# Second layer of a four-layer graph network: one coordinate's four hats multiplied in ahead of the matmul, the other's after it

## The chip, the cores and the metric

The kernel runs on one core of one Trainium2 chip. The metric is the device time of the whole program in microseconds, the median of its runs. All times below are microseconds unless marked ns; "clock" is the share of 2.4 GHz that the chip granted to TensorE, so 0.50 is 1.2 GHz.

## What is computed

Four graph layers follow one another on 100,000 nodes with 16 features and 50,000 edges, each with its own message function. The change is in the second (index 1), which is this:

```
h = max(layernorm(x), 0)
x_j = h[dst]                       # one row of 16 features for each edge
bx = linear_basis(edge_attr_2[:, 0], 4)     # four hats max(0, 1 - |u - c|/dx)
by = linear_basis(edge_attr_2[:, 1], 4)
msg = sum over u, v of bx_u * by_v * (x_j @ W[u, v])      # W: 4 x 4 x 16 x 16
x = x + segment_sum(msg, src)
```

The first layer's message is the row times an edge weight, the third and the fourth contract the row and eight edge attributes with a weight. All four sum the messages by one end of the edge, add them to the nodes, and normalise.

## The kernel before, in words

**Edges in tiles.** Edges are sorted by the node they are summed into (once by `dst`, for layers 0 and 2, and once by `src`, for 1 and 3) and stand in DRAM as 448 tiles of 128 edges, one edge to a partition. The kernel works on groups of G = 8 tiles, so an edge stage is 56 groups, in a ring of four buffers (`rows0` to `rows3`, `rec0` to `rec3`); the loops are `for i in range(ROUNDS)` over 14 rounds and `for k in range(RING)` over 4. Group g = 4 i + k.

**What each engine does in a group of layer 1 (l == 1).** There is no scheduler: each engine runs its own list of instructions in the written order, and semaphores (`e["..."]`) tie them.

- SP (`refill`, L379): loads the record of group g + 4 once DVE's `spread` and ScalarE's `lo` of group g are done; and stores the running sums (`keep_run`, L389) of the group before.
- POOL (`gather`, L485): eight indirect DMAs that fetch 128 rows of 16 features each, into `rows[k]`. It waits for the group's record and until the buffer was taken (`used`).
- ScalarE (`features` L854, `hat_factors` L821 and L825, `partition_of` L834 and L838): copies the transposed rows to SBUF (`featT`), makes the eight hats of each edge (`hats`), and a one-hot like matrix `at_lo` of the node within a block.
- TensorE (`group`): transposes the rows (L651), makes all 16 products of each edge in four matmuls of 512 columns (`product` L623, `late_product` L599), of which two stand in banks of `psK` that the sums use too, then sums the group before over its edges in eight matmuls of 224 columns (`sums_of` L578, each recorded as two), and then runs four matmuls whose result nobody reads (`spin` L550, also two records each).
- VectorE (`messages`, `spread_out`, `run`): the 16 products of hats (L1235, `basis`), a comparison (L1181, `columns`), four multiplications of the products by the hats, read from PSUM (L1242), one sum over 16 (L1247) into `raw`, the message laid out by node column (L1186), and eight steps of a running sum that is cut where a node block ends (L1217), for the group before.

```
V.tensor_reduce(v3(raw[par]), prod..., AX.X, ALU.add)            # L1247: 128 x 2048 -> 128 x 128
spread_out(k); run(i, k, second, third)                           # group(): L1186, then L1217 x8
sp.wait_ge(e["spread"], g + 1); sp.wait_ge(e["lo"], g + 1)        # refill(): before the fetch of g + 4
```

**The stages around it.** POOL sorts the edges by `src` into place (L469) up to the start of layer 1's gathers, under which the node stage of layer 1 runs. After the last running sum of layer 1, SP loads the sums back (L431), VectorE and ScalarE run the node stage of layer 2 (from L1142), and its last store releases the gathers of layer 2. `expand` on ScalarE, after the edge stage of layer 0, builds the block weights `W1`, `W2`, `W3` in SBUF.

Of the kernel before, what the change touches and what calls it, by code (L numbers as in the profile page):

```python
# [4 lines left out]
P = 128  # L5
# [27 lines left out]
G = 8  # L33
GROUPS = T // G
RING = 4
# [38 lines left out]
def build_gnn(nc, x_in, src_in, dst_in, attr2_in, attr8_in, attr8_rev_in, ew_in, w0_in, slw_in, w1_in,  # L74
# [10 lines left out]
    with ctx:  # L85
        def sb(name, shape, dt=f32):
            return ctx.enter_context(nc.sbuf_tensor(name, shape, dt))
# [39 lines left out]
        w1raw = sb("w1raw", [P, 256])  # L127
# [47 lines left out]
        def late(words):  # L175
# [20 lines left out]

        wide = [natS[:, i * 1024:(i + 1) * 1024] for i in range(4)]
# [45 lines left out]
        names = ("taken", "bandT", "bandS", "prod", "used", "preact", "silu", "hats", "hatsraw",  # L243
                 "abs", "lo", "spread", "summed", "run")
        lacks = [("bandT", "bandS", "prod", "used", "preact", "silu", "hats", "hatsraw"),
                 ("taken", "preact", "silu"),
                 ("taken", "preact", "silu", "hats", "hatsraw"),
                 ("taken", "hats", "hatsraw")]
# [77 lines left out]
        def _(sp):  # L326
# [4 lines left out]
            with nc.allow_non_contiguous_dma(reason="the last column of edges and small weights"):  # L331
# [30 lines left out]
                for v in range(8):  # L362
                    band = slice(D * v, D * v + D)
                    load(v3(w1raw[:, :])[band, :, :], w1_in.rearrange("a b i o -> i (a b) o"), weights)
# [70 lines left out]
        def _(pool):  # L435
# [38 lines left out]
            for l in range(4):  # L474
                e = ed[l]
                used = e["bandT" if l else "taken"]
# [46 lines left out]
        def _(pe):  # L523
# [28 lines left out]
            for l in range(4):  # L552
# [3 lines left out]
                if l == 1:  # L556
                    parts = [(0, 32 * m, 32, W1[:, m * 512:(m + 1) * 512]) for m in range(4)]
                elif l == 2:
# [85 lines left out]

                def group(i, k, first=False, second=False):
                    g = i * RING + k
                    if l:
# [8 lines left out]
                    if n == 4:  # L656
# [8 lines left out]
                        if l == 1:  # L665
                            spin(4)
# [73 lines left out]
        def _(act):  # L740
# [73 lines left out]
            def edges(l):  # L814
# [30 lines left out]
                def features(i, k):  # L845

                    act.wait_ge(e["bandT"], i * RING + (k + 1))
                    ps = psT[:, (k % 2) * P:(k % 2 + 1) * P]
# [16 lines left out]
                def group(i, k, started=True):  # L865
                    if l == 2 and k == 0:
                        root_rows(i, k)
                    if l:
# [15 lines left out]
            def expand():  # L884

                act.wait_ge(weights, WEIGHTS)
                for v in range(8):
                    m = rowmask[:, v:v + 1]
                    S.activation(W1[:, v * 256:(v + 1) * 256].rearrange("p (o k) -> p o k", k=D),
                                 w1raw[:, :].rearrange("p (k o) -> p o k", o=D), ACT.Copy, scale=m)  # L890
# [74 lines left out]
        def _(dve):  # L965
# [208 lines left out]
            STEPS = [2, 3, 3, 1]  # L1174

            def edges(l):
# [14 lines left out]
                def run(i, k, first=False, second=False):  # L1191
# [3 lines left out]
                    for t in range(G):  # L1195
                        if l in (1, 2):
# [23 lines left out]

                def messages(i, k):
# [10 lines left out]
                    elif l == 1:  # L1232
                        dve.wait_ge(e["hats"], g + 1)
                        hv = hats[par][:, :].rearrange("p (u c n) -> p u c n", c=2, n=4)
                        own.did(V.tensor_tensor(basis.rearrange("p (u a b) -> p u a b", a=4, b=4),  # L1235
                                                hv[:, :, 0, :, None].to_broadcast([P, G, 4, 4]),
                                                hv[:, :, 1, None, :].to_broadcast([P, G, 4, 4]), ALU.mult))
# [64 lines left out]

                for k in range(RING):
                    group(0, k, k == 0, k == 1, k == 2)
# [106 lines left out]
```

## Time and profile before

| | us |
|---|---|
| median of 3 runs | 4100.09 (4098.22 to 4101.16) |
| the profiled execution, its own time | 4101.11 |
| its span in the trace | 4099.4 |
| busy: DVE / POOL / PE / ACT | 2887.3 / 2740.2 / 2193.6 / 1186.5 |
| mean granted TensorE clock | 0.758 |

The busy time adds all instructions of an engine over the span, and the span holds nine stages with different limits; which engine ends last in the edge stage of layer 1 has to be read there. In rows of the timeline the columns are start, duration of the merged piece, engine, line, operation, output and input, count, and in brackets the idle time of the engine before it with what ended it. A row of the windows has the stretch, its length, the busy time of PE, PE's weight loads, DVE, ACT and POOL with their instructions, then the granted clock, the share of the DMA engines and GB/s. In rows by line, the two numbers behind the first bar are the sum in us and the mean of one in ns.

### The profile page before, as it was taken

The numbers are of one execution on the slowest core, as the hardware profiler recorded it, in microseconds if no ns is written. First come the engines' busy times: TensorE is split into PE (matmuls) and PEld (weight loads), VectorE is DVE, ScalarE is ACT, GpSimd is POOL, SyncE is SP. The second block draws the span as 40 slices with busy tenths as digits, with TensorE's granted clock in tenths as the row PEclk, the third lists the DMA queues.
The fourth block names the chain that finished last, engine by engine and source line by source line (L and its number), as shares of the span: only waits on it lengthen the run. The fifth ranks groups of instructions, "written<-read, shape, count | busy, mean of one in ns | idle before, by whom it ended". The sixth has DMA issues, their size and how long they took to land.

```text
span 4099.4 us, 32233 instructions
## 1 busy us (share of the span) xinstructions
PE 2193.6 (54%) x9228; PEld 1618.4 (39%) x9228; DVE 2887.3 (70%) x4333; ACT 1186.5 (29%) x2974; POOL 2740.2 (67%) x2799
## 2 busy tenths in 40 slices
PE   1200027878710000888888027677614666668998
PEld 1100027767610000566566015555513455544554
DVE  8894026666563000899999779999877888877898
ACT  1000013333340000444444235555413344430111
POOL 3777777777777777776664037777705777755776
PEclk7555569999955555788888558888856888889999
DMA  6001013333551000233334323333552333451110
GB/s 186 9 18 62 8 33 114 106 105 106 98 127 41 5 5 7 75 96 97 92 92 98 102 68 105 106 106 111 95 136 80 105 102 102 111 92 34 36 36 27
DMA packets 198742, 321.41 MB, mean 78 GB/s; under 512 B 83898, under 2 KB 165802, under 8 KB 191907
## 3 DMA queue, kind: packets, MB, share of 16 engines
q1 hardware_dynamic: 111056, 265.61, 18.8%
q0 software_dynamic: 82368, 21.64, 9.0%
q10 hardware_dynamic: 5140, 32.09, 2.1%
q8 instruction: 74, 1.21, 0.1%
q14 instruction: 104, 0.85, 0.1%
HBM read 66.90 MB, written 252.21 MB: 78 GB/s over the span
## 4 chain that ended last, share of the span: by engine, by line
POOL 52%; issue 20%; DVE 18%; PE 7%; DMA 2%; SPq 1%; ACT 0%; POOLq 0%; DVEq 0%
POOL rows L485 31%; POOL edges_by_dst L469 9%; POOL edges_by_src L469 9%; PE psX L726 5%; DVE work L1217 5%; DVE natD L1242 3%; DVE psX L1247 3%; POOL natD L516 1%; DMA rows<-table,rec 1%; DVE h L1094 1%; DVE natS L1356 1%; DVE psX L1091 1%; POOL x L512 1%; POOL x L504 1%; PE psK L706 1%
## 5 line engine op out<-in xcount | busy, mean ns | idle before, releaser
L485 POOL DMA_INDIRECT rows<-table,rec x1792 | 1693.6, 945 | 901.9 <-issue 534.4
L578 PE MATMUL psK<-work 128*128 128x224 f32 x2688 | 701.1, 422 | 457.2 <-DVE work L1186 291.5
L578 PEld LDWEIGHTS psK<-work 128*128 128x128 f32 x2688 | 611.4, 234 | 562.3 <-issue 522.2
L834 ACT ACTIVATE work<-iota,rec 128x128 f32<-128x128 f32 x1792 | 546.0, 391 | 575.8 <-PE psK L578 357.8
L1217 DVE SCALAR_TENSOR_TENSOR work<-work,keep,psK 128x224 f32<-128x224 f32 x1344 | 601.2, 447 | 60.6 <-PE psK L578 14.6
L469 POOL DMA_INDIRECT edges_by_dst<-natD,pos x391 | 374.6, 958 | 183.8 <-issue 127.0
L651 PE MATMUL psX<-ident,rows 128*128 128x128 f32 x168 | 52.2, 311 | 781.6 <-DMA rows<-table,rec 781.6
L469 POOL DMA_INDIRECT edges_by_src<-natS,pos x391 | 374.4, 957 | 128.3 <-issue 128.3
L1186 DVE TENSOR_TENSOR work<-at_hi,psX 128x1792 f32<-128x1792 f32 x224 | 452.4, 2020 | 6.2 <-ACT psX L876 0.4
L550 PE MATMUL psX<-keep,ident 128*128 128x256 f32 x1548 | 372.6, 388 | 0.0
L726 PE MATMUL psX<-natD,work 112*128 112x512 f32 (+1 forms) x896 | 350.0, 544 | 25.1 <-DMA work<-scan_by_column 17.2
L651 PEld LDWEIGHTS psX<-ident,rows 128*128 128x128 f32 x168 | 24.8, 147 | 796.8 <-issue 497.6
L516 POOL TENSOR_TENSOR natD<-natS 128x512 f32<-128x512 f32 x196 | 244.5, 1266 | 129.6 <-DVE natS L1356 129.6
L854 ACT ACTIVATE natD<-psX 128x128 f32<-128x128 f32 x112 | 31.0, 277 | 1016.9 <-PE psX L651 1016.9
L550 PEld LDWEIGHTS psX<-keep,ident 128*128 128x128 f32 x1548 | 305.3, 197 | 37.5 <-issue 1.5
L1226 DVE TENSOR_TENSOR psX<-rows,rec 128x128 f32<-128x128 f32 x56 | 17.1, 305 | 427.9 <-DMA rows<-table,rec 427.9
L572 PEld LDWEIGHTS psK<-work 128*112 128x112 f32 x1792 | 259.8, 221 | 73.8 <-DVE work L1186 42.2
L1235 DVE TENSOR_TENSOR natD<-hats 128x128 f32<-128x128 f32 x56 | 15.9, 284 | 381.5 <-ACT hats L825 381.5
L572 PE MATMUL psK<-work 128*112 128x128 f32 x1792 | 271.1, 323 | 12.1 <-DVE work L1186 12.0
L1356 DVE TENSOR_TENSOR natS<-psX,h 128x1024 f32<-128x1024 f32 x196 | 238.9, 1219 | 44.3 <-PE psX L726 44.3
L838 ACT ACTIVATE work<-work,one 128x1024 f32<-128x1024 f32 x224 | 257.2, 1148 | 7.3
L1210 DVE SCALAR_TENSOR_TENSOR natS<-natS,keep,psK 112x256 f32<-112x256 f32 x448 | 215.3, 481 | 55.2 <-PE psK L572 34.6
(151 smaller groups left out, 2916.6 us busy)
## 6 DMA issues: line engine op xcount, KB each, us to landing
scan<-work SPq DMA_DIRECT2D x168, 896.0 KB
scan_by_column<-natS SPq DMA_DIRECT2D x56, 896.0 KB
rows<-table,rec POOLq DMA_INDIRECT x1792
table<-h ACTq DMA_DIRECT2D x28, 896.0 KB, 3.6
work<-scan SPq DMA_DIRECT2D x168, 112.0 KB, 2.0
rec<-edges_by_dst SPq DMA_DIRECT2D x112, 84.0 KB, 1.9
work<-scan_by_column SPq DMA_DIRECT2D x56, 112.0 KB, 2.0
edges_by_dst<-natD,pos POOLq DMA_INDIRECT x391
```

Of the source, the lines that this page charges most:

```text
L469: pool.indirect_dma_start(out=rec_by[s].ap(), out_offset=bass.IndirectOffsetOnAxis(ap=pos[s][0:n, u:u + 1], axis=0), in_=nat[0:n, u * F:(u ...
L485: pool.indirect_dma_start(out=rows[k][:, u * D:(u + 1) * D], out_offset=None, in_=table.ap(), in_offset=bass.IndirectOffsetOnAxis(ap=rec[k ...
L516: nc.gpsimd.tensor_tensor(hf, w[:, :, :, 0:8], w[:, :, :, 8:16], ALU.add).then_inc(up["half"], 1)
L550: nc.tensor.matmul(psT[:, 256:512], ident[:, :], keep[0][:, 0:256], start=True, stop=True)
L572: k = nc.tensor.matmul(psK[0:HB, o:o + P], spread[par][:, t * BW + half * HB:t * BW + (half + 1) * HB], at_lo[par][:, t * P:(t + 1) * P], ...
L578: nc.tensor.matmul(psK[:, o:o + BW], at_lo[par][:, t * P:(t + 1) * P], spread[par][:, t * BW:(t + 1) * BW], start=True, stop=True)\
L726: k = nc.tensor.matmul(psQ[q % 2][:, o:o + wide_by * 256], sums_in[c % 2][:, m // 7 * P:(m // 7 + 1) * P], W4[0:HB, m % 7 * 256:(m % 7 + w ...
L834: a = S.activation(at_lo[par][:, t * P:(t + 1) * P], iota1[:, :], ACT.Abs, bias=field(l, k, LO[ORDER[l]])[:, t, :])
L838: S.activation(at_lo[par], at_lo[par], ACT.Relu, scale=-1.0, bias=one[:, :]).then_inc(e["lo"], 1)
L1186: V.tensor_tensor(spread[par].rearrange("p (u c f) -> p u c f", c=BC, f=D), v3(at_hi[par][:, :], BC)[:, :, :, None].to_broadcast([P, G, BC ...
L1217: V.scalar_tensor_tensor(acc[par][:, t * BW:(t + 1) * BW], was, keep[s][:, bass.ds(q * G + t, 1)], psK[:, o:o + BW], ALU.mult, ALU.add).th ...
L1356: V.tensor_tensor(products(q)[0], psQ[q % 2].rearrange("p (u k i) -> p u k i", k=D, i=D), v3(h[:, bass.ds(c * CW + 64 * q, 64)])[:, :, Non ...
```

## The change

TensorE no longer makes 16 products of an edge and leaves the weighting to VectorE. VectorE first multiplies each edge's row by the four hats of the second coordinate (`outer_rows`, 16 x 4 = 64 values an edge, for the group after the present one). TensorE transposes these in four blocks of 128, ScalarE copies all 512 columns to SBUF, and four matmuls of 128 columns with a block-diagonal `W1` sum over features and second hat at once. They leave 64 values an edge, which VectorE multiplies by the four hats of the first coordinate and sums over four. All products now fit one PSUM bank (`psP[0]`). The `spin` of this layer goes with the rewritten branch. The hats of group g + 1 are made ahead of the partition matrix of group g, and POOL's permission to refill `rows` comes from `outer` instead of `bandT`.

```diff
-                used = e["bandT" if l else "taken"]
+                used = e[("taken", "outer", "bandT", "bandT")[l]]
...
-                if l == 1:
-                    parts = [(0, 32 * m, 32, W1[:, m * 512:(m + 1) * 512]) for m in range(4)]
-                elif l == 2:
+                if l == 2:
...
+                def outer_products(g):
+
+                    pe.wait_ge(e["outer"], g + 1)
+                    for m in range(4):
+                        a = nc.tensor.transpose(psT[:, m * P:(m + 1) * P], outer[:, m * P:(m + 1) * P], ident[:, :])
+                    a.then_inc(e["bandT"], 1)
+                    pe.wait_ge(e["bandS"], g + 1)
+                    if g:
+                        pe.wait_ge(e["used"], g)
+                    for m in range(4):
+                        a = nc.tensor.matmul(psP[0][:, m * P:(m + 1) * P], outerT[:, m * P:(m + 1) * P], W1[:, 0:P],
+                                             start=True, stop=True)
+                    a.then_inc(e["prod"], 1)
...
-                        if l == 1:
-                            spin(4)
...
+                    if l == 1:
+                        S.activation(outerT, psT, ACT.Copy).then_inc(e["bandS"], 1)
+                        return
...
+                    if l == 1 and i * RING + (k + 1) < GROUPS:
+
+                        i1, k1 = divmod(i * RING + (k + 1), RING)
+                        act.wait_ge(rec_in[k1], i1 * 16 + (PAST_REC[l] + 16))
+                        hat_factors(i1, k1)
                     act.wait_ge(rec_in[k], i * 16 + (PAST_REC[l] + 16))
-                    if l == 1:
-                        hat_factors(i, k)
...
+                def outer_rows(g):
+
+                    i, k = divmod(g, RING)
+                    dve.wait_ge(e["hats"], g + 1)
+                    dve.wait_ge(gath[k], i * GATHERED + (PAST_GATHERED[l] + GATHERED))
+                    V.tensor_tensor(outer.rearrange("p (u b i) -> p u b i", b=4, i=D),
+                                    v3(rows[k][:, :])[:, :, None, :].to_broadcast([P, G, 4, D]),
+                                    hat_of(k, 1)[:, :, :, None].to_broadcast([P, G, 4, D]), ALU.mult)\
+                        .then_inc(e["outer"], 1)
...
                         columns(i, k)
-                        own.settle()
-                        for m in range(4):
-                            dve.wait_ge(e["prod"], g * 4 + (m + 1))
-                            V.tensor_tensor(prod[:, m * 512:(m + 1) * 512].rearrange("p (u o k) -> p u o k", o=D, k=D),
-                                            product_at[m].rearrange("p (u o k) -> p u o k", o=D, k=D),
-                                            v3(basis)[:, 2 * m:2 * m + 2, None, :].to_broadcast([P, 2, D, D]),
-                                            ALU.mult).then_inc(e["used"], 1)
-                        dve.wait_ge(e["used"], g * 4 + 4)
-                        own.did(V.tensor_reduce(v3(raw[par]), prod.rearrange("p (u o k) -> p u o k", o=D, k=D),
+                        dve.wait_ge(e["prod"], g + 1)
+                        V.tensor_tensor(prod[:, 0:512].rearrange("p (u o a) -> p u o a", o=D, a=4),
+                                        psP[0].rearrange("p (u o a) -> p u o a", o=D, a=4),
+                                        hat_of(k, 0)[:, :, None, :].to_broadcast([P, G, D, 4]), ALU.mult)\
+                            .then_inc(e["used"], 1)
+                        dve.wait_ge(e["used"], g + 1)
+                        own.did(V.tensor_reduce(v3(raw[par]), prod[:, 0:512].rearrange("p (u o a) -> p u o a", o=D, a=4),
                                                 AX.X, ALU.add))
+                        if g + 1 < GROUPS:
+                            outer_rows(g + 1)
```

In `expand`, eight masked copies of a 128 x 256 weight become four copies of 64 partitions, and the eight loads of `w1raw` bring a quarter of the bytes each.

The written order on VectorE, in one group of the middle of layer 1. Before (natD is the tile that holds `basis` and `prod`, later also `outer`; psX and psK are the two halves of PSUM):

```order
L1235 TENSOR_TENSOR natD<-hats 128x128 [waits e1_hats]
L1181 TENSOR_TENSOR at_hi<-iota,rec 128x112 [waits rec0]
L1242 TENSOR_TENSOR natD<-psX,natD 128x512 [waits e1_prod,dve_step]
L1242 TENSOR_TENSOR natD<-psX,natD 128x512 [waits e1_prod]
L1242 TENSOR_TENSOR natD<-psK,natD 128x512 [waits e1_prod] x2
L1247 TENSOR_REDUCE psX<-natD 128x128 [waits e1_used]
L1186 TENSOR_TENSOR work<-at_hi,psX 128x1792 [waits dve_step]
L1217 SCALAR_TENSOR_TENSOR work<-work,keep,psK 128x224 [waits e1_run,out1,e1_summed]
L1217 SCALAR_TENSOR_TENSOR work<-work,keep,psK 128x224 [waits e1_run] x7
```

The same place in the changed kernel, from the multiplication of group g (L1274) on; L1255 is the product of rows and hats of group g + 1, L1212 the former L1186, L1243 the former L1217, L1207 the former L1181:

```order
L1274 TENSOR_TENSOR natD<-psX,hats 128x512 [waits e1_prod]
L1279 TENSOR_REDUCE psX<-natD 128x128 [waits e1_used]
L1255 TENSOR_TENSOR natD<-rows,hats 128x512 [waits gath1,e1_hats]
L1212 TENSOR_TENSOR work<-at_hi,psX 128x1792 [waits dve_step]
L1243 SCALAR_TENSOR_TENSOR work<-work,keep,psK 128x224 [waits e1_run,out1,e1_summed]
L1243 SCALAR_TENSOR_TENSOR work<-work,keep,psK 128x224 [waits e1_run] x3
L1243 SCALAR_TENSOR_TENSOR work<-work,keep,psK 128x224 [waits e1_run,e1_summed]
L1243 SCALAR_TENSOR_TENSOR work<-work,keep,psK 128x224 [waits e1_run] x3
L1207 TENSOR_TENSOR at_hi<-iota,rec 128x112 [waits rec1]
```

The wait for the gathered rows now stands on VectorE, between the sum over four and the laying out of group g.

TensorE in the same group, in the changed kernel; L649 are the transposes, L655 the products, L578 the sums of the group before:

```order
L649 MATMUL psX<-ident,natD 128x128 [waits e1_outer]
L649 MATMUL psX<-ident,natD 128x128 x3
L655 MATMUL psX<-natD 128x128 [waits e1_used,e1_bandS]
L655 MATMUL psX<-natD 128x128 x3
L578 MATMUL psK<-work 128x224 [waits e1_run,e1_lo,e1_spread]
L578 MATMUL psK<-work 128x224 x3
L578 MATMUL psK<-work 128x224 [waits e1_run]
L578 MATMUL psK<-work 128x224 x3
```

Before, this place held L651 once, two L623, two L599, eight L578 and four L550; the sums now wait for the running sum in two halves and for nothing of the products.

## Rows read from the trace of the kernel before

**Rows 1.** Windows: first gather to last running sum of layers 1 to 3
```profile
1631.60:2269.50 637.90, 541.72 (x1850) 378.52 (x1850) 598.57 (x896) 275.46 (x840) 422.94 (x448) 0.81 0.33 90
2412.10:3003.50 591.40, 404.45 (x1890) 323.93 (x1890) 522.65 (x1009) 302.84 (x783) 423.38 (x448) 0.83 0.40 100
3099.90:3687.90 588.00, 374.80 (x2072) 288.77 (x2072) 472.32 (x727) 227.28 (x617) 423.58 (x448) 0.82 0.41 98
```
**Rows 2.** Source L485 in layers 1 and 3: min/median/max ns, first to last start
```profile
L485 POOL DMA_INDIRECT rows<-table,rec x448: 938/944/1016, 1631.6 to 2230.1; - x150
  DMA rec<-edges_by_src: 53.5, 34
...
L485 POOL DMA_INDIRECT rows<-table,rec x448: 940/944/1086, 3099.9 to 3658.8; - x150
```
**Rows 3.** Timeline, one group in the middle of layer 1, VectorE
```profile
2019.44 0.28 DVE L1235 TENSOR_TENSOR natD<-hats 128x128 f32<-128x128 f32 x1
2019.64 0.27 DVE L1181 TENSOR_TENSOR at_hi<-iota,rec 128x112 f32<-128x112 f32 x1
2019.95 1.29 DVE L1242 TENSOR_TENSOR natD<-psX,natD 128x512 f32<-128x512 f32 x2
2021.15 1.28 DVE L1242 TENSOR_TENSOR natD<-psK,natD 128x512 f32<-128x512 f32 x2
2022.47 2.29 DVE L1247 TENSOR_REDUCE psX<-natD 128x128 f32<-128x2048 f32 x1
2024.80 2.02 DVE L1186 TENSOR_TENSOR work<-at_hi,psX 128x1792 f32<-128x1792 f32 x1
2026.73 3.83 DVE L1217 SCALAR_TENSOR_TENSOR work<-work,keep,psK 128x224 f32<-128x224 f32 x8
2030.47 0.28 DVE L1235 TENSOR_TENSOR natD<-hats 128x128 f32<-128x128 f32 x1
```
**Rows 4.** Groups of instructions by line, 3120 to 3620 (50 groups of layer 3)
```profile
L1275 DVE TENSOR_REDUCE natD<-natD 128x128 f32<-128x1024 f32 x50 | 61.0, 1220 | 1.7
L572 PE MATMUL psK<-work 128*112 128x128 f32 x1600 | 239.7, 321 | 7.1 <-DVE work L1186 7.1
L623 PE MATMUL psX<-natD 64*128 64x512 f32 x200 | 76.4, 848 | 18.3 <-ACT natD L854 18.3
```
**Rows 5.** Timeline, TensorE and ScalarE pieces that give durations at both clock levels
```profile
2026.11 0.27 PE L651 MATMUL psX<-ident,rows 128*128 128x128 f32 x1
...
3611.00 0.47 PE L651 MATMUL psX<-ident,rows 128*128 128x128 f32 x1 [4.47 <-DMA rows<-table,rec]
1130.00 3.33 PE L578 MATMUL psK<-work 128*128 128x224 f32 x8 [5.65 <-DVE work L1217]
...
2026.41 0.28 ACT L854 ACTIVATE natD<-psX 128x128 f32<-128x128 f32 x1 [5.97 <-PE psX L651]
1169.62 1.76 ACT L774 ACTIVATE psK<-h,slw 128x1792 f32<-128x1792 f32 x1 [2.09 <-DVE x L1114]
```
**Rows 6.** Timeline, the end of layer 3's gathers and sums, and SP's first load after
```profile
3658.77 0.94 POOL L485 DMA_INDIRECT rows<-table,rec  x1 [0.30 <-issue]
3668.63 0.33 PE L651 MATMUL psX<-ident,rows 128*128 128x128 f32 x1 [2.35 <-DMA rows<-table,rec]
3685.85 2.03 DVE L1210 SCALAR_TENSOR_TENSOR natS<-natS,keep,psK 112x256 f32<-112x256 f32 x4 [0.94 <-PE psK L572]
3693.35 6.86 SPq L431 DMA_DIRECT2D work<-scan_by_column  x7
```
**Rows 7.** Timeline, the end of layer 1's edge stage
```profile
2256.53 2.02 DVE L1186 TENSOR_TENSOR work<-at_hi,psX 128x1792 f32<-128x1792 f32 x1
2265.60 3.83 DVE L1217 SCALAR_TENSOR_TENSOR work<-work,keep,psK 128x224 f32<-128x224 f32 x8 [3.30 <-PE psK L578]
2273.81 56.35 SPq L431 DMA_DIRECT2D work<-scan  x45
```
**Rows 8.** VectorE additions with two SBUF inputs in layer 2, by line, 2450 to 2950
```profile
L1301 DVE TENSOR_TENSOR x<-x,bias 128x256 f32<-128x256 f32 (+1 forms) x49 | 19.4, 396 | 1.7
```

More of the change, by code:

```diff
@@ L126, in build_gnn @@
         bias16 = sb("bias16", [P, D])
-        w1raw = sb("w1raw", [P, 256])
+        w1raw = sb("w1raw", [P, 4 * D])
         w3raw = sb("w3raw", [P, P])
@@ L195, in build_gnn @@
         small2 = natS[:, 4096:4096 + 4 * CH]
+        outer, outerT = prod[:, 1024:1536], prod[:, 1536:2048]
         wide = [natS[:, i * 1024:(i + 1) * 1024] for i in range(4)]
@@ L241, in build_gnn @@
         dve_step = sem("dve_step")
-        names = ("taken", "bandT", "bandS", "prod", "used", "preact", "silu", "hats", "hatsraw",
+        names = ("taken", "outer", "bandT", "bandS", "prod", "used", "preact", "silu", "hats", "hatsraw",
                  "abs", "lo", "spread", "summed", "run")
-        lacks = [("bandT", "bandS", "prod", "used", "preact", "silu", "hats", "hatsraw"),
+        lacks = [("outer", "bandT", "bandS", "prod", "used", "preact", "silu", "hats", "hatsraw"),
                  ("taken", "preact", "silu"),
-                 ("taken", "preact", "silu", "hats", "hatsraw"),
-                 ("taken", "hats", "hatsraw")]
+                 ("taken", "outer", "preact", "silu", "hats", "hatsraw"),
+                 ("taken", "outer", "hats", "hatsraw")]
         ed = [{n: sem(f"e{l}_{n}") for n in names if n not in lacks[l]} for l in range(4)]
@@ L363, in _ @@
                     band = slice(D * v, D * v + D)
-                    load(v3(w1raw[:, :])[band, :, :], w1_in.rearrange("a b i o -> i (a b) o"), weights)
+                    load(v3(w1raw[:, :])[band, :, :], w1_in[:, v % 4, :, :].rearrange("a i o -> i a o"), weights)
                     load(w3raw[band, :], Wmsg_in.rearrange("i j h -> i (j h)"), weights)
@@ L867, in group @@
                         root_rows(i, k)
+                    if l == 1 and i == 0 and k == 0:
+                        act.wait_ge(rec_in[k], PAST_REC[l] + 16)
+                        hat_factors(0, 0)
                     if l:
                         features(i, k)
+                    if l == 1 and i * RING + (k + 1) < GROUPS:
+                        i1, k1 = divmod(i * RING + (k + 1), RING)
+                        act.wait_ge(rec_in[k1], i1 * 16 + (PAST_REC[l] + 16))
+                        hat_factors(i1, k1)
                     act.wait_ge(rec_in[k], i * 16 + (PAST_REC[l] + 16))
-                    if l == 1:
-                        hat_factors(i, k)
                     partition_of(i, k, started)
@@ L886, in expand @@
                 act.wait_ge(weights, WEIGHTS)
+                for b in range(2):
+                    half, other = slice(64 * b, 64 * b + 64), slice(64 - 64 * b, 128 - 64 * b)
+                    S.activation(W1[half, half].rearrange("p (o a) -> p o a", a=4),
+                                 w1raw[half, :].rearrange("p (a o) -> p o a", o=D), ACT.Copy)
+                    S.activation(W1[half, other], w1raw[half, :], ACT.Copy, scale=0.0)
                 for v in range(8):
                     m = rowmask[:, v:v + 1]
-                    S.activation(W1[:, v * 256:(v + 1) * 256].rearrange("p (o k) -> p o k", k=D),
-                                 w1raw[:, :].rearrange("p (k o) -> p o k", o=D), ACT.Copy, scale=m)
                     S.activation(W3[:, v * P:(v + 1) * P].rearrange("p (h j) -> p h j", j=T2),
@@ L1172, in nodes_twice @@
                 own.close()
-            STEPS = [2, 3, 3, 1]
+            STEPS = [2, 2, 3, 1]
             def edges(l):
@@ L1195, in run @@
                     for t in range(G):
-                        if l in (1, 2):
+                        if l == 2:
                             if t == 0:
@@ L1219, in run, with hat_of @@
                                                ALU.mult, ALU.add).then_inc(e["run"], 1)
+                def hat_of(k, coordinate):
+                    return hats[k % 2][:, :].rearrange("p (u c n) -> p u c n", c=2, n=4)[:, :, coordinate, :]
+                def outer_rows(g):
[6 more added lines that the diff above has]
+                        .then_inc(e["outer"], 1)
                 def messages(i, k):
@@ L1301, in root @@
                     V.tensor_tensor(v3(xs), v3(xs), bias16[:, None, :].to_broadcast([P, nb * 8, D]), ALU.add)
+                if l == 1:
+                    outer_rows(0)
                 for k in range(RING):
```

9 lines of the change are left out of this document (3 added, 6 removed).

## The prediction

> **What bounds the kernel now.** I first cut the trace into the edge stages, because the change acts in one of them. The windows [rows 1] show three of them, 56 groups each: layer 1 takes 637.9 us, layer 2 591.4 and layer 3 588.0. In layer 1 VectorE is busy for 598.57 of 637.90, the highest share of any engine in any stage; in layer 3 it has 472.32 of 588.00. The gathers' source view says who waits [rows 2]: in layer 3 POOL goes from its first gather to its last in 558.9 us and waits for no record, in layer 1 the same 448 gathers take 598.5, and 53.5 us of that are 34 waits for a record. A record is fetched only after VectorE's `spread`, so this is POOL held back by VectorE. One group on VectorE's timeline [rows 3] closes the case: from 2019.44 to 2030.47, 11.03 us, piece joins piece without a wait. The layer has two speeds in it: VectorE's 11.03 us a group, and POOL's, 558.9 x 8 / 447 = 10.00 us a group.
>
> **What the change does to VectorE.** Removed from each group [rows 3]: L1235 (0.28), four multiplications of 512 (1.29 + 1.28) and the sum over 2048 (2.29), 5.14 us. Added:
> - a multiplication of 512 from PSUM by hats: the same shape as one L1242, half of 1.29 = 0.65;
> - a sum of 512 elements into 128. The trace has 2048 into 128 (2.29) and 1024 into 128 (1.22 [rows 4]); the line through both gives 1.22 - 1.07 / 2 = 0.69. Bounds: 0.65, as a multiplication of as many elements, and 1.22;
> - the product of rows and hats, 512 elements, both inputs in SBUF. The nearest rows are L1235 (128 elements, 0.28) and L1301 (256, mean 0.396 [rows 8]); 0.116 for 128 more gives 0.63, a multiplication from PSUM 0.65. I take 0.65, bounds 0.6 and 0.8.
>
> Added 1.99, removed 5.14, so VectorE needs 11.03 - 3.15 = 7.9 us a group. That is below POOL's 10.00. **POOL becomes the bound**, and of the 3.15 only 11.03 - 10.00 = 1.03 a group can be had; the other 2.1 become a wait of VectorE for the gathered rows.
>
> **Is anything else in the way?** I go through one group in the new steady state, in times after the rows of group g land:
> - VectorE: outer product of g to 0.65, `spread` of g-1 to 2.7, running sum of g-2 to 6.5, comparison to 6.7, multiplication and sum of g to 8.1, then idle to 10.0.
> - TensorE and ScalarE between the outer product and the multiplication: four transposes of 0.27, a copy of 512 columns on ScalarE, four matmuls of 128 columns, taken at 0.27 each like the transposes. The copy lies between 0.28 for 128 columns and 1.76 for 1792 [rows 5]: 0.28 + 1.48 x 384 / 1664 = 0.62. Together 2.8, so the products are there at 3.5 and are wanted at 6.7. This chain costs nothing as long as `spread` and running sum (2.02 + 3.83 [rows 3]) cover it; without them it would cost its 2.8. At the slow clock (0.47 a transpose [rows 5]) it is 4.4 and still covered.
> - The wait for rows now stands ahead of `spread` of the group before, which releases the record of g+3. That fetch starts at 2.7 and POOL wants it when the two groups in between are issued, some 18 us later. The waits of [rows 2] should go.
> - ScalarE's own list grows by 0.62 - 0.28 a group on an engine that is busy for 275 of 638 us [rows 1]: nothing. The hats of g+1 are made one group early and are ready long before the rows land.
> - `expand`, the weight loads and the node stage of layer 1 lie beside POOL's sorting DMAs, which run up to the layer's first gather; what they save is worth nothing. If that cover were gone they would still only be shorter.
>
> **The spins.** TensorE loses four matmuls a group that only kept it busy. Before, it was busy for 541.72 / 56 = 9.7 us a group at a granted clock of 0.81; after, I get 8 x 0.27 for transposes and products and, at the upper level, half of 2 x 3.33 [rows 5] for the sums, about 5.5 of 10. The stage that shows what this does is layer 3 [rows 4]: per group 4.79 + 1.53 for its two large terms, no spin, the same gathers with their period of 10.00, and a granted clock of 0.82 [rows 1], hardly less than with spins. So I expect a mean clock near 0.8 and no cost. The Trainium skill speaks against it (TensorE: Matmul & The Clock Gate, section HAM oscillation): a matmul loop with waits between its bursts is throttled again and again. By that the stage would run at the lower of the two levels, which is the third rival below; layer 3's row shows both levels in a mixture, and its groups did not get longer.
>
> **The sum.** Before, from POOL's first gather to the end of the last running sum: 1631.6 [rows 2] to 2265.60 + 3.83 = 2269.43 [rows 7], 637.8 us. After:
> - first to last gather: 558.9, as in layer 3 [rows 2];
> - last gather to landed: 3668.63 - 3658.77 = 9.9. This is long because the last tiles of every stage are padding, which I take from layer 3, whose edges have the same order [rows 6];
> - outer product of the last group 0.65, `spread` 2.02, running sum 3.83, comparison, multiplication and sum 0.27 + 0.65 + 0.69: 8.1;
> - from the last `spread` to the end as before, 2269.43 - 2256.53 = 12.9 [rows 7].
>
> Together 589.8, **48.0 less**. Against it, SP's first load after the stage comes 3693.35 - 3687.88 = 5.5 after the last sum in layer 3 [rows 6] and 4.4 in layer 1 now [rows 7]; the end of the stage will look like layer 3's, so I add 1.1. The node stage of layer 2 and everything behind it are a chain without slack to this one and move up by the whole amount. The profiled execution took 4101.1, so 4101.1 - 46.9 = 4054.2; the median of the runs shown is 1.0 lower than it, which makes **4053 us**. The forecast's own spread is the landing (7 to 13), the ends of the sums (TensorE at either level, 3 us) and SP's load: 4046 to 4062.
>
> **The rivals.**
> 1. *POOL slows down.* The new product of rows and hats has both inputs in SBUF and runs beside POOL's gathers; were POOL held for all of its 0.65 us, its period would be 10.65 and the time 4053 + 0.65 x 56 = 4089. The Trainium skill (GPSIMD Engine Reference, its table of specifications) says that GpSimd shares its SBUF interfaces with VectorE and contends with VectorE instructions that have two SBUF inputs. For it: the length of the instruction. Against it: layer 2 has one of 0.396 in each group beside L1181 [rows 8], 0.67 in all, more than layer 3, and its stage is 3.4 us longer for all reasons together, 0.06 a group [rows 1]. Chance 0.06.
> 2. *Something small remains*, waits for records or a TensorE half a group late, and the period is 10.3 to 10.5 in place of 10.0: 4053 + 0.4 x 56 = 4075. For it: VectorE has 2.1 us of slack and four engines must keep it. Against it: layer 3 keeps 10.00 with VectorE at 8.4 a group [rows 1]. Chance 0.09.
> 3. *The other side: TensorE at 1.2 GHz becomes the bound.* Without spins the clock stays at the lower level through the stage. Then eight transposes and products of 0.47, a copy of 0.62 between them during which TensorE stands, some 0.2 of handovers and two halves of sums at 3.33 [rows 5] make 3.76 + 0.82 + 6.66 = 11.24 us a group, in one strict order, against 11.03 now: 56 x 0.21 = 12 us slower than before, 4112. It decides from the point where TensorE's list takes over 11.03; at the mixture of layer 3 it takes about 7. For it: the spins were taken out. Against it: layer 3's clock of 0.82 without any. Chance 0.05.
> 4. *The chain is not covered*: VectorE finds no product when it gets there and waits for all 2.8 us, 7.9 + 2.8 = 10.7 a group, or 10.9 with the handovers; 56 x 0.9 gives 4103, no change. The order written down, `spread` and running sum in between, speaks against it. Chance 0.03.
>
> That the multiplications are not removed can be excluded: VectorE's written order has one of 512 where four stood.
>
> **How the numbers follow.** The forecast has what is left, 0.77. The range takes the forecast's own spread with 2 us below it for a shorter start, 4044, and reaches up through rival 2, whose period may be 10.5 and more, to 4084; outside lie rivals 1, 3 and 4, with 0.14, and some 0.04 below. A measurement of this kernel can tell some 0.2%, 8 us, from no change. Faster by more than that: the forecast and rivals 1 and 2, 0.92. Within it: rival 4, 0.03. Slower: rival 3, 0.05.
>
> **What would show it.** Right: the gathers of layer 1 from first to last in about 559 us with no wait for a record; groups 10.0 apart; VectorE waiting some 2 us a group for gathered rows; new pieces of 0.65, 0.69 and 0.65; a granted clock near 0.8; the stage 590 long. Wrong: VectorE's wait ends with TensorE (rival 4 or 3; clock 0.5 tells which), gathers more than 1.25 apart (1), waits for records (2), or a time outside 4044 to 4084.

## The result

The changed kernel takes 4059.05 us (median of 6 runs, 4055.81 to 4062.04), beside 4098.57 for the kernel before (median of 6 runs, 4096.96 to 4101.16): ratio 0.9903, 95% interval 0.9891 to 0.9916, so 40 us less, 34 to 45 by the interval. Forecast were 4053 and a range of 4044 to 4084. The profiled execution took 4052.83, with a span of 4051.1.

### The profile page after: what moved, and what is told of

Same layout as the page of the kernel before. It is cut to its first block, busy times and chain, and to the rows that moved or that the text cites. A ratio compares the mean times of both kernels' runs of the same rounds, so it can differ in the third digit from the quotient of the medians.

```text
span 4051.1 us, 31611 instructions
## 1 busy us (share of the span) xinstructions
PE 2032.8 (50%) x8948; PEld 1553.2 (38%) x8948; DVE 2714.0 (67%) x4165; ACT 1200.8 (30%) x2970; POOL 2743.6 (68%) x2799
## 4 chain that ended last, share of the span: by engine, by line
POOL 63%; issue 21%; DVE 7%; PE 7%; DMA 2%; SPq 1%; ACT 0%; POOLq 0%; DVEq 0%
POOL rows L487 42%; POOL edges_by_dst L471 9%; POOL edges_by_src L471 9%; PE psX L740 5%; POOL natD L518 1%; DMA rows<-table,rec 1%; DVE h L1120 1%; DVE natS L1392 1%; DVE psX L1117 1%; POOL x L514 1%; POOL x L506 1%; PE psK L720 1%; DVE work L1243 0%; SPq L432 0%; SPq L433 0%
## 5 line engine op out<-in xcount | busy, mean ns | idle before, releaser
L578 PE MATMUL psK<-work 128*128 128x224 f32 x2688 | 670.1, 407 | 460.3 <-DVE work L1212 291.0
L578 PEld LDWEIGHTS psK<-work 128*128 128x128 f32 x2688 | 584.9, 225 | 520.7 <-issue 487.0
L1243 DVE SCALAR_TENSOR_TENSOR work<-work,keep,psK 128x224 f32<-128x224 f32 x1344 | 601.0, 447 | 57.6 <-PE psK L578 7.6
L1212 DVE TENSOR_TENSOR work<-at_hi,psX 128x1792 f32<-128x1792 f32 x224 | 451.9, 2017 | 4.3 <-ACT psX L899 0.4
L1255 DVE TENSOR_TENSOR natD<-rows,hats 128x512 f32<-128x512 f32 x56 | 38.9, 695 | 507.8 <-DMA rows<-table,rec 507.7
L649 PE MATMUL psX<-ident,natD 128*128 128x128 f32 x224 | 41.4, 313 | 607.6 <-DVE natD L1255 607.6
L552 PE MATMUL psX<-keep,ident 128*128 128x256 f32 x1100 | 271.3, 396 | 0.0
L1392 DVE TENSOR_TENSOR natS<-psX,h 128x1024 f32<-128x1024 f32 x196 | 238.8, 1218 | 44.3 <-PE psX L740 44.3
L649 PEld LDWEIGHTS psX<-ident,natD 128*128 128x128 f32 x224 | 26.8, 155 | 625.8 <-issue 497.6
L740 PEld LDWEIGHTS psX<-natD,work 112*128 112x128 f32 x896 | 165.6, 191 | 179.3 <-issue 95.0
L552 PEld LDWEIGHTS psX<-keep,ident 128*128 128x128 f32 x1100 | 223.1, 203 | 28.5
```

What stands on the lines that cost most here:

```text
L552: nc.tensor.matmul(psT[:, 256:512], ident[:, :], keep[0][:, 0:256], start=True, stop=True)
L578: nc.tensor.matmul(psK[:, o:o + BW], at_lo[par][:, t * P:(t + 1) * P], spread[par][:, t * BW:(t + 1) * BW], start=True, stop=True)\
L740: k = nc.tensor.matmul(psQ[q % 2][:, o:o + wide_by * 256], sums_in[c % 2][:, m // 7 * P:(m // 7 + 1) * P], W4[0:HB, m % 7 * 256:(m % 7 + w ...
L1212: V.tensor_tensor(spread[par].rearrange("p (u c f) -> p u c f", c=BC, f=D), v3(at_hi[par][:, :], BC)[:, :, :, None].to_broadcast([P, G, BC ...
L1243: V.scalar_tensor_tensor(acc[par][:, t * BW:(t + 1) * BW], was, keep[s][:, bass.ds(q * G + t, 1)], psK[:, o:o + BW], ALU.mult, ALU.add).th ...
L1392: V.tensor_tensor(products(q)[0], psQ[q % 2].rearrange("p (u k i) -> p u k i", k=D, i=D), v3(h[:, bass.ds(c * CW + 64 * q, 64)])[:, :, Non ...
```

## The profile after

The windows of the edge stage of layer 1, from its first gather to the end of its last running sum, in the changed kernel (columns as before):

```profile
1633.60:2226.80 593.20, 377.80 (x1570) 314.40 (x1570) 425.96 (x728) 292.82 (x837) 425.77 (x448) 0.80 0.38 97
```

The stage is 593.2 us long, where [rows 1] show 637.9. VectorE's busy time fell from 598.6 to 426.0, 172.6 us or 3.08 a group (3.15 were forecast), and TensorE is busy for 378 us at a granted clock of 0.80, with no spins. The source view of the gathers in the same stage:

```profile
L487 POOL DMA_INDIRECT rows<-table,rec x448: 940/944/1418, 1633.6 to 2194.7; - x150
  issue: 136.2, 447
  DMA rec<-edges_by_src: 3.7, 1
...
  DVE natD L1255: 507.7, 55
```

The 34 waits for records of [rows 2] are down to the one that starts the stage, and now it is VectorE that waits for gathered rows, 55 times. The rows by wait (us in total, times, the longest) divide these waits, and show how often VectorE waited for products:

```profile
DVE natD L1255 <- DMA rows<-table,rec: 507.7, 55, 377.4
DVE natD L1274 <- PE psX L655: 5.7, 2, 3.8
```

The 377.4 us are VectorE's idle time before the first group, most of it ahead of this stage; the other 54 waits add up to 130.3 us, 2.4 us each, where the forecast had 2.1. The first to the last gather take 561.1 us. One group on the timeline, VectorE, TensorE and ScalarE, with one of POOL's gathers:

```profile
1902.45 0.69 DVE L1274 TENSOR_TENSOR natD<-psX,hats 128x512 f32<-128x512 f32 x1
1903.17 0.69 DVE L1279 TENSOR_REDUCE psX<-natD 128x128 f32<-128x512 f32 x1
1906.80 0.94 POOL L487 DMA_INDIRECT rows<-table,rec  x1 [0.30 <-issue]
1907.01 0.69 DVE L1255 TENSOR_TENSOR natD<-rows,hats 128x512 f32<-128x512 f32 x1 [3.15 <-DMA rows<-table,rec]
1907.62 2.01 DVE L1212 TENSOR_TENSOR work<-at_hi,psX 128x1792 f32<-128x1792 f32 x1
1907.75 1.11 PE L649 MATMUL psX<-ident,natD 128*128 128x128 f32 x4 [3.57 <-DVE natD L1255]
1908.91 0.60 ACT L863 ACTIVATE natD<-psX 128x512 f32<-128x512 f32 x1 [6.24 <-PE psX L649]
1909.55 3.89 DVE L1243 SCALAR_TENSOR_TENSOR work<-work,keep,psK 128x224 f32<-128x224 f32 x8
1909.56 2.07 PE L655 MATMUL psX<-natD 128*128 128x128 f32 x8 [0.69 <-ACT natD L863]
1913.54 0.69 DVE L1274 TENSOR_TENSOR natD<-psX,hats 128x512 f32<-128x512 f32 x1
```

These answer to [rows 3]: four multiplications and a sum over 2048 have become three pieces of 0.69, and the products are there at 1911.63, 1.9 us ahead of the multiplication at 1913.54. The idle 3.15 us is VectorE's slack in this group. The end of the stage, which answers to [rows 6, 7]:

```profile
2194.67 0.94 POOL L487 DMA_INDIRECT rows<-table,rec  x1 [0.30 <-issue]
2208.97 0.69 DVE L1255 TENSOR_TENSOR natD<-rows,hats 128x512 f32<-128x512 f32 x1 [2.98 <-DMA rows<-table,rec]
2218.89 7.92 DVE L1243 SCALAR_TENSOR_TENSOR work<-work,keep,psK 128x224 f32<-128x224 f32 x16
2231.18 0.36 SPq L433 DMA_DIRECT2D work<-scan  x1
```

The last gathered rows land 14.3 us after the last gather starts; the sums end 17.8 us later, at 2226.81, and SP's first load follows after 4.4 us.

## The experiments

Open after this: why the runs save 40 us and not 47, whether POOL really is the bound, whether the cover of the chain over TensorE matters, and what the spins were worth. All ratios are to the kernel before in the same set of runs. "Gathers" below is the time from the start of the first gather of layer 1 to the start of the last, "long" the number of its 448 gathers (224 in e6) that the timeline prints above 0.96 us, and "excess" what these long ones take above 0.94 us, in sum.

| kernel | median us | ratio, 95% | gathers us | long, excess us |
|---|---|---|---|---|
| changed (first) | 4059.05 | 0.9903, 0.9891 to 0.9916 | 561.1 | 14, 3.1 |
| e1 changed | 4055.95 | 0.9905, 0.9889 to 0.992 | 566.1 | 24, 7.5 |
| e2 spins back | 4051.09 | 0.9896, 0.9881 to 0.9912 | 562.9 | 18, 4.9 |
| e3 hats in PSUM | 4046.89 | 0.9884, 0.9869 to 0.9899 | 558.5 | 7, 0.6 |
| e4 before, no spins | 4095.39 | 1.0004, 0.9995 to 1.0013 | 596.1 | 2, 0.1 |
| e5 product moved back | 4116.81 | 1.005, 1.0034 to 1.0067 | 616.7 | 6, 0.9 |
| e6 half the gathers | 3913.54 | 0.9553, 0.9537 to 0.9569 | 420.9 | 30, 3.3 |
| e7 product made twice | 4057.98 | 0.9911, 0.9895 to 0.9928 | 572.8 | 45, 14.9 |
| e8 hats in PSUM, spins | 4043.78 | 0.9875, 0.9859 to 0.9892 | 558.2 | 3, 0.2 |
| e9 changed | 4050.80 | 0.9891, 0.9873 to 0.9909 | 563.2 | 19, 5.3 |
| e10 hats in PSUM | 4046.78 | 0.9875, 0.9857 to 0.9893 | 558.4 | 5, 0.4 |
| e11 hats in PSUM, spins | 4044.99 | 0.9873, 0.9855 to 0.989 | 558.3 | 3, 0.2 |
| e12 spins back | 4053.85 | 0.9894, 0.9876 to 0.9912 | 566.9 | 27, 9.2 |

e1 to e4 ran in one set, e5 to e8 in a second and e9 to e12 in a third. In each row in which POOL sets the pace (all but e4, e5 and e6), the gathers less the excess are 557.7 to 558.6 us: the long gathers are all that tells these rows apart.

**The changed kernel again (e1).** No edit.

> The changed kernel once more, to have a second profile and more runs beside the same runs of before. Theory (POOL sets the period of layer 1): ratio 0.990 +- 0.001, gathers of layer 1 from first to last in 559 to 562 us, no wait for records but the first. The open part is that the runs shown save 40 us and not the 47 that were predicted, while the one profile saves 48: if this is the spread of the landing of the last gathers, the last gather of layer 1 lands anywhere from 9 to 16 us after its issue and the stages of layers 2 and 3 vary too.

The ratio is as expected, and the last rows land 10.0 us after the last gather's start, within the 9 to 16. But the gathers took 566.1 us where 559 to 562 were expected, 5.0 more than in the first profile, of the same code. The timeline of this run shows where:

```profile
1653.23 0.94 POOL L487 DMA_INDIRECT rows<-table,rec  x1 [0.31 <-issue]
1654.40 0.69 DVE L1255 TENSOR_TENSOR natD<-rows,hats 128x512 f32<-128x512 f32 x1 [4.33 <-DMA rows<-table,rec]
1654.48 1.43 POOL L487 DMA_INDIRECT rows<-table,rec  x1 [0.30 <-issue]
...
1675.80 0.69 DVE L1255 TENSOR_TENSOR natD<-rows,hats 128x512 f32<-128x512 f32 x1 [2.87 <-DMA rows<-table,rec]
1676.21 1.10 POOL L487 DMA_INDIRECT rows<-table,rec  x1 [0.31 <-issue]
```

The gather that starts at 1654.48 takes 1.43 us where its neighbour takes 0.94, and it starts while the product of rows and hats (L1255) runs. It ends at 1655.91, 0.82 us after that product's end at 1655.09. The one at 1676.21 ends at 1677.31, again 0.82 after the end of its product (1675.80 + 0.69). Leaving out the two at the very start of the stage, all long gathers of this run stand beside such a product; of the 56 products, 22 meet a gather that way. (In the first profile of the changed kernel it is 13.) So this looks like rival 1 of the prediction, in part. The next experiment takes away what the rival names, the second input in SBUF.

**The hats read from PSUM (e3).** One more ScalarE instruction a group writes the hats to a free PSUM bank too, so the product has one input in SBUF in place of two:

```diff
                     act.wait_ge(e["hatsraw"], i * RING + (k + 1))
+                    S.activation(psP[1][:, (k % 2) * 64:(k % 2) * 64 + 64], hats[k % 2][:, :], ACT.Relu, scale=-1.0,
+                                 bias=one[:, :])
...
-                    return hats[k % 2][:, :].rearrange("p (u c n) -> p u c n", c=2, n=4)[:, :, coordinate, :]
+                    at = psP[1][:, (k % 2) * 64:(k % 2) * 64 + 64] if coordinate else hats[k % 2][:, :]
+                    return at.rearrange("p (u c n) -> p u c n", c=2, n=4)[:, :, coordinate, :]
```

> The changed kernel with the hats for the product of rows and hats read from PSUM (one more ScalarE instruction a group), so that this product has only one SBUF input. If such products hold POOL's gathers (rival 1): gathers of layer 1 shorter by up to 2 us and fewer of them above 960 ns, and 2 to 7 us faster than the changed kernel. If not: the same time within 2 us.

The source view of the gathers of layer 1 in this kernel:

```profile
L487 POOL DMA_INDIRECT rows<-table,rec x448: 940/944/1047, 1631.3 to 2189.9; - x150
```

No gather takes over 1.05 us any more, and the whole row of gathers takes 558.5 us, as in layer 3 before. The time is 9 us below e1, more than the 2 to 7 expected, and the gathers are 7.6 us shorter in place of up to 2. It could be that the products merely fall between the gathers now. They do not: 19 gathers of this run start 0.05 to 0.57 us after the start of a product, and none of the 19 takes over 0.95 us. Two pairs of rows show it, first a product (L1258) with such a gather, then the comparison (L1209), which still has both inputs in SBUF:

```profile
1673.78 0.69 DVE L1258 TENSOR_TENSOR natD<-rows,psX 128x512 f32<-128x512 f32 x1 [3.27 <-DMA rows<-table,rec]
1673.86 0.94 POOL L487 DMA_INDIRECT rows<-table,rec  x1 [0.30 <-issue]
...
1708.76 0.27 DVE L1209 TENSOR_TENSOR at_hi<-iota,rec 128x112 f32<-128x112 f32 x1
1708.80 1.04 POOL L487 DMA_INDIRECT rows<-table,rec  x1 [0.30 <-issue]
```

The second gather ends at 1709.84, once more 0.81 us after the end of the VectorE instruction (1709.03). Five of the seven long gathers that are left are of this kind; the other two are the first of the stage. The second time, beside the changed kernel of the same set:

> The changed kernel a third time, beside the three variants on one chip. Ratio to before 0.9895 to 0.991; gathers of layer 1 in 561 to 567 us with 14 to 24 of them above 960 ns. A product that meets a gather's start costs up to 0.5 us, and which groups meet one changes from run to run: that would be the spread of 4056 to 4062 seen in the runs of this kernel.

> The hats for the product read from PSUM, second time. If one SBUF input is what frees the gathers: 558 to 559 us for the gathers of layer 1, ratio 0.988 to 0.989, 5 to 9 us below the changed kernel of the same call.

e10 has 558.4 us of gathers against 563.2 in e9, as expected, and 4046.78 against 4050.80, 4 us less where 5 to 9 were expected (20 gathers start 0.05 to 0.57 us after a product's start, none over 0.95 us). In the profiles the finding is clean: 561.1, 566.1 and 563.2 us with both inputs in SBUF, 558.5 and 558.4 with one, and the stage is 593.9 and 592.9 us long in e1 and e9, 588.4 and 586.6 in e3 and e10. In the times the intervals of the ratios overlap, though no run of e3 or e10 is as slow as the fastest of the changed kernel beside it (4048.78 against 4053.36, 4048.47 against 4049.58); 4 to 9 us is the size, no closer. The ratios of e9, 0.9891, and of e10, 0.9875, lie just below the ranges that were expected for them.

**The product made twice (e7).** A first product goes to a part of `prod` that nobody reads:

```diff
+                    V.tensor_tensor(prod[:, 512:1024].rearrange("p (u b i) -> p u b i", b=4, i=D),
+                                    v3(rows[k][:, :])[:, :, None, :].to_broadcast([P, G, 4, D]),
+                                    hat_of(k, 1)[:, :, :, None].to_broadcast([P, G, 4, D]), ALU.mult)
```

> The changed kernel with the product of rows and hats made twice (the first into a part of prod that nobody reads), 1.3 us a group with two SBUF inputs. VectorE has 2.1 us of slack, so its own time is no cost. If a gather that starts beside such an instruction is held until it ends, as the long gathers of the changed kernel show (1.36 to 1.46 us, each beside an outer product): nearly every group has such a gather, 0.3 to 0.65 us each, and the layer is 10 to 30 us longer than in the changed kernel, ratio 0.993 to 0.998, with over 40 gathers above 960 ns. If the hold has another cause: ratio 0.990 and some 20 long gathers.

```profile
L487 POOL DMA_INDIRECT rows<-table,rec x448: 940/944/1455, 1631.1 to 2203.9; - x150
```

The profile shows it: 45 long gathers, 572.8 us from first to last, 14.3 more than in e3 and 6.7 to 11.7 more than in the three profiles of the changed kernel. The excess, 14.9 us against 0.6 in e3, accounts for these 14.3. The longest is no longer than before (1.455 us): a gather is held by one of the two products, not by the pair. The time did not follow as expected: 0.9911 lies outside 0.993 to 0.998, and its interval holds the ratio of the changed kernel. The stage of the profile is 600.9 us long, 12.5 more than in e3, and 0.9911 - 0.9884 = 0.0027 is 11 us, which fits; it is only 7 to 8 us longer than in the changed kernel, where 10 to 30 were expected, and that difference is too small for these runs.

**Half the gathers (e6).** Four of the eight gathers of each group of layer 1 are left out, with the counts that the later waits expect; half of the messages of that layer are then made from rows that stood in the buffers, so the output is not the right one.

```diff
-                    for u in range(G):
+                    for u in range(0, G, 2 if l == 1 else 1):
```

> The changed kernel with only four of the eight gathers of each group of layer 1 (the other four tiles keep the rows that stood in the buffer). If POOL sets the period: POOL needs 5 us a group, the next bound is VectorE with 7.9 to 8.2, the layer is about 105 us shorter, 3950, ratio 0.964. If something else holds the layer at 10 us (TensorE at the lower clock, the record loads): ratio near 0.990.

```profile
1850.68 0.94 POOL L488 DMA_INDIRECT rows<-table,rec  x1 [3.16 <-DMA rec<-edges_by_src]
1853.27 0.69 DVE L1280 TENSOR_REDUCE psX<-natD 128x128 f32<-128x512 f32 x1
1853.88 0.68 DVE L1256 TENSOR_TENSOR natD<-rows,hats 128x512 f32<-128x512 f32 x1
1854.47 2.01 DVE L1213 TENSOR_TENSOR work<-at_hi,psX 128x1792 f32<-128x1792 f32 x1
1861.72 0.68 DVE L1256 TENSOR_TENSOR natD<-rows,hats 128x512 f32<-128x512 f32 x1
```

With fewer gathers the stage is VectorE's again: no wait ahead of L1256, POOL waits 3.16 us for a record, and the period is 1861.72 - 1853.88 = 7.84 us. This is VectorE's need in the changed kernel, forecast as 7.9, and it shows that POOL's gathers, and nothing else, held the stage at 10. Of TensorE it shows this only at the clock of this run: with its work closer together it was granted 0.92 in this stage, against 0.80 in the changed kernel. That TensorE does not bound at 0.80 is shown by the changed kernel itself, where VectorE waits for products twice, 5.7 us in all. The kernel is 36 us faster than expected: the stage is 453.2 us long (1631.3 to 2084.55), 140 less than in the changed kernel, of which 56 x (10.0 - 7.84) = 121 come from the period. The other 19 lie in the held gathers and at the two ends of the stage (the first group needs 5 us of gathers in place of 10, and POOL is far enough ahead that VectorE does not wait for the last rows); how they divide is not shown.

**The product moved back (e5).** `outer_rows(g + 1)` is called after `run` in place of before `spread_out`:

```diff
-                        if g + 1 < GROUPS:
-                            outer_rows(g + 1)
...
                         run(i, k, second, third)
+                    if l == 1 and i * RING + (k + 1) < GROUPS:
+                        outer_rows(i * RING + (k + 1))
```

> The changed kernel with the product of rows and hats of group g+1 moved behind the running sum of the group, so that nothing covers the chain from it over TensorE, ScalarE and TensorE to the multiplication. If the cover was what made this chain free (rival 4): VectorE waits 2.6 to 4.2 us a group for products, the period of layer 1 is 10.5 to 11.5 us, and the kernel is 25 to 80 us slower than the changed one, ratio to before 0.997 to 1.010. If the chain never mattered: ratio 0.990.

```profile
L1255 DVE TENSOR_TENSOR natD<-rows,hats x56: 684/684/752, 1642.1 to 2272.0; 128x512 f32<-128x512 f32 x56
...
1905.91 0.68 DVE L1255 TENSOR_TENSOR natD<-rows,hats 128x512 f32<-128x512 f32 x1
1906.51 0.27 DVE L1207 TENSOR_TENSOR at_hi<-iota,rec 128x112 f32<-128x112 f32 x1
1910.11 0.69 DVE L1274 TENSOR_TENSOR natD<-psX,hats 128x512 f32<-128x512 f32 x1 [3.33 <-PE psX L655]
1910.83 0.69 DVE L1279 TENSOR_REDUCE psX<-natD 128x128 f32<-128x512 f32 x1
1911.56 2.02 DVE L1212 TENSOR_TENSOR work<-at_hi,psX 128x1792 f32<-128x1792 f32 x1
```

VectorE now waits 3.33 us for the products, and POOL waits for records again (39 times, 72.7 us). The 56 products start 629.9 us apart from first to last, 11.45 us a group. The kernel is slower than the one before, ratio 1.005: all of the change's gain and more hangs on where one instruction stands. This is rival 4, which the written order kept from happening; the prediction had put it at 10.9 us a group and no change, too little by half a microsecond a group.

**The spins (e4, e2, e12; e8, e11 with the hats in PSUM).** e4 takes them out of the kernel before; e2 and e12 put four behind the sums of the changed kernel, e8 and e11 do so with e3's edit:

```diff
                         for half in range(2):
                             sums(i, k, half, second)
                             if l == 0:
                                 spin(4 + 2 * half)
+                        if l == 1:
+                            spin(4, psP[1])
```

(`spin` takes a second argument for where its result goes; e8 and e11 leave it in `psT`, since the hats stand in `psP[1]`.)

> The kernel before with only the spins of layer 1 left out. VectorE bounds the layer at 11.03 us a group and its products are there early, so this should be the same as before, ratio 0.999 to 1.001, with a granted clock of 0.7 to 0.8. If the spins were worth their place: slower, since the products in PSUM would come late at 1.2 GHz; 0.5 us a group would be 28 us, 1.007.

```profile
1631.30:2268.60 637.30, 509.28 (x1402) 322.90 (x1402) 598.25 (x896) 275.42 (x840) 422.70 (x448) 0.73 0.32 90
```

The stage of the kernel before keeps its 637 us at a clock of 0.73 in place of 0.81: the spins were worth nothing there, as expected.

> The changed kernel with the four idle matmuls a group put back behind the sums of layer 1. If taking the spins out cost nothing: same time as the changed kernel within 2 us, ratio to before 0.990, with a granted clock in the layer of 0.85 to 0.93 in place of 0.80. If the missing 7 us come from TensorE's lower clock: 3 to 7 us faster than the changed kernel, 0.9885. If TensorE were the bound: slower.

> Spins without the hats in PSUM, second time. If the 5 us of the first time were their own gain: again 3 to 5 us below the changed kernel of the same call. If they were chance: within 2 us of it.

e2 was 4.9 us faster than e1, which by itself would have spoken for a cost of the lower clock; but e12 was 3.1 us slower than e9, which neither of its two expectations had, so no gain of the spins shows in the changed kernel. The clock of e2's stage was 0.88, that of e12's 0.86. What differs between these profiles is again how many gathers are long (18 against 24 in the first pair, 27 against 19 in the second), which moves the gathers by 3.2 us down and 3.7 us up.

> Both edits that gained something: the hats for the product read from PSUM, and four idle matmuls a group put back. If the gain of the spins (5 us in the run before) is one of its own, the time is 4042, ratio 0.987. If it was only a shift of when the product meets the gathers, nothing is left of it once the product has one SBUF input: the same as with the hats in PSUM alone, 0.9884 +- 0.001.

> Hats in PSUM and spins, second time. If spins have a gain of their own: again some 3 us below the variant without them of the same call. If not: within 2 us of it.

With the hats in PSUM and spins, 4043.78 and 4044.99 are the fastest times of the study. In the third set, e11 is 1.8 us below the hats in PSUM alone (4046.78), within the 2 us that were called nothing, with intervals that overlap almost fully. e8 has no such partner in its set, and its ratio of 0.9875 lies between the two expectations, 0.987 and 0.9884, and within the 0.001 of the second. Whether the spins add these 2 us stays open; that both variants beat the kernel before by 1.2% and the changed one by some 4 to 9 us is shown.

## Why the prediction was right, and where a term was off

- *What bounds the layer before, and what after*: right. Before, VectorE; after, POOL with 10.0 us a group. e6 shows it from the other side, with 7.84 us once POOL is out of the way.
- *VectorE's new cost*: three terms of 0.65, 0.69 and 0.65 measured 0.69 each on the timeline (from its start to that of the next instruction the product of rows and hats takes 0.61, the multiplication 0.72), and the group 7.84 against 7.9.
- *First to last gather, 558.9 "as in layer 3"*: this term was too small. It measured 561.1, 566.1 and 563.2, 2 to 7 us more. The cause is the mechanism of rival 1, shown by e3 and e10 (558.5 and 558.4 without it) and e7 (572.8 with twice of it). The rival had the mechanism and not the size: it let every product hold POOL for its full length, 36 us; in fact only a gather whose start falls into a product is held, and 13 to 22 products of 56 met one at up to 0.5 us each. The measured hold allows an estimate: a start is held from 0.05 to 0.57 us after the product's start, out of the 1.25 us from one gather to the next, so if the two fell together by chance 23 products of 56 would meet one at 0.26 us on average, 6 us in all; the three profiles have an excess of 3.1 to 7.5. The argument against it took the length of layer 2's stage as a sign that no hold takes place there. The trace of the kernel before has it:

```profile
2433.30 0.42 DVE L1301 TENSOR_TENSOR x<-x,bias 128x256 f32<-128x256 f32 x1
2433.36 1.18 POOL L485 DMA_INDIRECT rows<-table,rec  x1 [0.30 <-issue]
```

  Six gathers of that layer are held by L1301 or L1181, 0.6 us in sum, too little to be seen in the length of a stage: these instructions take 0.42 and 0.27 us, so a start falls into them less often and is held for less.
- *Landing of the last rows, 9.9*: measured 14.3, 10.0 and 10.9 in the three profiles. That the late landing has to do with the padding at the end of the edge list is not tested, and its cause stays open.
- *From there to the end of the sums, 8.1 + 12.9 = 21.0*: measured 17.8, 17.8 and 18.9; the forecast had taken over the 3.30 us that VectorE waited for the last sums [rows 7], and most of it is gone. *SP's load, 5.5 after the end*: measured 4.4, as before, so the 1.1 us added there were not due.
- *The stage in sum*: forecast 589.8, measured 593.2, 593.9 and 592.9, a saving of 44 to 45 us in place of 48.0. The difference is made by the gathers (+2 to +7) and the landing (0 to +4), less the end (-2 to -3): that the sum came out within 4 us is in part luck, as these misses have opposite signs.
- *The spins and the clock*: right. 0.80 was granted without spins where "near 0.8" was expected, and it cost nothing: products were 1.9 us early even in the group shown, whose four transposes took 1.11 us where those of other groups took 0.66. The Trainium skill's rule (TensorE: Matmul & The Clock Gate, section HAM oscillation), by which a loop of matmul bursts with waits between them is throttled again and again, agrees with this mixture of both levels.
- *The chain over TensorE and ScalarE*: right. 5.7 us, in the first two groups, are all that VectorE waited for products; e5 shows what the cover is worth.
- *The time*: the runs of the changed kernel saved 39.5, 38.7 and 44.3 us in three sets, the stage 44 to 45, and 47 were forecast. What follows the stage took 1830.0 us in the profile before and 1824.3, 1829.3 and 1824.2 in the three after, 1823.0 in e4, whose code behind this stage is that of the kernel before, and 1820.1 in e2. So 5 to 10 us of the difference of two single executions are not the change's, and 39.5 and 44 are not to be told apart.

## What to carry to other kernels

When a change takes work from a busy engine, the saving ends where the next engine's own period begins; read that period in a stage where that engine already sets the pace. Put work for the next step ahead of the long instructions of this one, so that the way over other engines is covered: here that place decides between 1% faster and 0.5% slower. And beside a POOL that issues indirect DMAs without a break, give VectorE's longer instructions at most one SBUF input where a PSUM bank is free; here that was worth 4 to 9 us of 4055.

## What the hardware showed that was not expected

A product on VectorE with two inputs in SBUF holds a POOL indirect DMA whose start falls into it: the gather then ends 0.82 us after the product, and takes up to 1.46 us in place of 0.94. In e1 this begins with gathers that start 0.05 us after the product; one that starts 0.04 us after it is not held, nor is one that started 0.21 us ahead (1906.80, 0.94 us, in the group shown). The same 0.81 to 0.82 us stand behind the comparison of e3 (0.27 us) and L1301 in the kernel before (0.42 us), so the hold goes by the two SBUF inputs and not by this one product. The Trainium skill (GPSIMD Engine Reference, its table of specifications) names this contention of GpSimd with VectorE instructions that have two SBUF inputs; these runs agree, and the sizes are theirs. The product itself is little disturbed (0.69, at most 0.77 us). With one input in PSUM it took 0.69 us as well, and none of the 39 gathers that e3 and e10 started 0.05 to 0.57 us after a product's start took over 0.95 us.
